# First three batches in other PSUM banks, attention steps regrouped, last-but-one batch transposed by TensorE

**Profiler page.** How to read it: one execution, slowest core, us unless ns; L and a number is a source line. 1 busy time by engine, 2 the same in 40 slices (tenths; PEclk the granted TensorE clock), 3 DMA queues, 4 the chain that set the end, 5 groups by cost and what they waited for, 6 DMA issues and landing times.

```text
span 338.1 us, 5545 instructions
## 1 busy us (share of the span) xinstructions
PE 315.6 (93%) x1811; PEld 242.0 (72%) x1811; DVE 232.1 (69%) x454; ACT 172.6 (51%) x405; POOL 124.8 (37%) x70
## 2 busy tenths in 40 slices
PE   6939879999999999999999999999999999998695
PEld 2727657777777777777778777777877777886384
DVE  6584665859676776859676776868676676857562
ACT  4612337465555547466455547456454647455730
POOL 2650220442709062451709063351808063321130
PEclk9998999999999999999999999999999999999879
DMA  7602225344454546264453545263453634062302
GB/s 262 235 0 78 64 81 152 103 106 153 119 180 71 167 122 171 94 123 141 120 175 71 163 118 177 91 137 130 111 179 72 166 117 118 23 139 91 94 31 95
DMA packets 33020, 40.92 MB, mean 121 GB/s; under 512 B 7551, under 2 KB 15999, under 8 KB 33006
## 3 DMA queue, kind: packets, MB, share of 16 engines
q1 hardware_dynamic: 32862, 40.74, 42.9%
q10 hardware_dynamic: 144, 0.01, 0.0%
HBM read 28.22 MB, written 12.51 MB: 120 GB/s over the span
## 4 chain that ended last, share of the span: by engine, by line
PE 77%; DVE 8%; DMA 7%; ACT 4%; SPq 2%; issue 2%
PE ring_ps L856 37%; PE pv_ps L1017 23%; PE ring_ps L864 4%; PE s_ps L978 4%; PE s_ps L962 4%; PE ring_ps L926 4%; DMA ctx_sb<-ctx_dram 2%; DVE phig L659 2%; DMA kq_st<-shift_dram 2%; ACT v_h L440 2%; DVE v_l L660 2%; DMA shift_dram<-shift 1%; DVE shift L636 1%; DMA kq_st<-kq_dram 1%; DVE x L700 1%
## 5 line engine op out<-in xcount | busy, mean ns | idle before, releaser
L365 POOL TENSOR_TENSOR out_sb<-scaled,x 128x512 f32<-128x512 f32 x30 | 48.2, 1606 | 171.4 <-DVE scaled L711 170.8
L440 ACT CAST v_h<-ring_ps 128x256 fp32r<-128x256 f32 x64 | 23.8, 372 | 83.7 <-PE ring_ps L856 83.7
L445 ACT ACTIVATE probs<-s_ps,shift 128x512 f32<-128x512 f32 x60 | 41.1, 689 | 43.0 <-DVE shift L636 43.0
L659 DVE TENSOR_TENSOR phig<-ring_ps,pack_a 128x256 f32<-128x256 f32 x64 | 27.0, 422 | 46.3 <-ACT v_h L440 46.3
L1017 PE MATMUL pv_ps<-pt_h,v_h 128*128 128x512 f32 x128 | 57.2, 447 | 1.3 <-ACT pt_h L459 1.3
L723 DVE TENSOR_TENSOR pt_l<-pt,pt_h 128x512 fp32r<-128x512 f32 x60 | 44.6, 745 | 11.1 <-ACT pt_h L459 11.1
L1017 PE MATMUL pv_ps<-pt_l,v_h 128*128 128x512 f32 x128 | 52.0, 406 | 0.0
L1017 PE MATMUL pv_ps<-pt_h,v_l 128*128 128x512 f32 x128 | 51.6, 403 | 0.0
L856 PE MATMUL ring_ps<-pgv_wh,ctx_h 128*128 128x512 f32 x128 | 42.5, 413 | 4.4 <-ACT pgv_wh L412 1.6
L360 POOL TENSOR_TENSOR x_l<-x_sb,x_h 128x1024 fp32r<-128x1024 f32 x16 | 38.8, 2424 | 19.9 <-DVE x_h L571 17.2
L856 PE MATMUL ring_ps<-pgv_wl,ctx_h 128*128 128x512 f32 x128 | 40.5, 398 | 0.2 <-DVE pgv_wl L626 0.2
(11 more groups left out here) (101 smaller groups left out, 473.6 us busy)
## 6 DMA issues: line engine op xcount, KB each, us to landing
ctx_sb<-ctx_dram SPq DMA_DIRECT2D x16, 512.0 KB, 5.3
x_sb<-x_dram SPq DMA_DIRECT2D x16, 512.0 KB, 3.5
out_dram<-out_sb SPq DMA_DIRECT2D x32, 256.0 KB, 2.6
kq_st<-kq_dram SPq DMA_DIRECT2D x45, 128.0 KB, 3.2
kq_dram<-kq_parts SPq DMA_DIRECT2D x60, 64.0 KB, 2.1
inv_all<-inv_dram SPq DMA_DIRECT2D x15, 256.0 KB, 4.5
pgv_raw<-w_pgv_dram SPq DMA_DIRECT2D x1, 512.0 KB, 4.7
klast_all<-klast_dram SPq DMA_DIRECT2D x4, 128.0 KB, 2.7
```

The costliest lines, as they stand in the source:

```text
L365: nc.gpsimd.tensor_tensor(out_sb[b.of2()][:, c, :], scaled[:, c, :], x1[b.of4()][:, c, :], ALU.add).then_inc(out_saved, 1)
L440: nc.scalar.copy(v_h[a.of4()][:, j, :], bank(a, f"pgv{j}")[:, PG:]).then_inc(vh_saved, 1)
L445: nc.scalar.activation(probs[:, j, :], s_ps[j][:], ACT.Exp, bias=shift[:, j:j + 1].bitcast(F32), accum_out=rowsum[:, j:j + 1]).then_inc(ex ...
L659: nc.vector.tensor_tensor(phig[:, j, :], src[:, 0:PG], bpg, ALU.add)
```

**Timings so far.**

| what | value |
|---|---|
| time, median of 3 runs | 339.47 us (339.27 to 340.15) |
| profiled execution, its own time / its span | 339.86 us / 338.1 us |
| TensorE busy over the span | 315.6 us (93%) |
| VectorE / ScalarE / GpSimd busy | 232.1 / 172.6 / 124.8 us |
| TensorE busy in 10 to 20, 20 to 30, 30 to 40 us | 8.03, 6.34, 8.34 us |
| TensorE busy in 200 to 220 us | 19.81 us |
| granted TensorE clock in 20 to 30 us, 315 to 320, 320 to 325, 325 to 330 | 0.83, 0.79, 0.53, 1.00 |
| period of one slot in the loop (start of slot 3's second half to slot 4's) | 19.1 us |

**Task.**

```python
# layer 0 (CI = 128): linear attention without softmax, batch norm, residual
g_x = conv1x1(g_w, g_b, ctx).T ; theta_x = conv1x1(theta_w, theta_b, x).T ; phi_x = conv1x1(phi_w, phi_b, ctx)
W = theta_x @ phi_x / 512
y = (W @ g_x).T
x1 = batch_norm(conv1x1(w_w, w_b, y)) + x
# layer 1 (D = 32): softmax attention, residual
q = Wq x1 + bq ; k = Wk ctx + bk ; v = Wv ctx + bv
out = v @ softmax(q.T k, axis=keys).T + x1
```

**Modification.** Batches 0 to 2 get banks of their own for several items (`first_banks`), since `s_ps` and `pv_ps` are not yet in use; slots 0 to 2 are written in another order on every engine, and slot 2 does attention by key block over both output halves. Slots 2 to 5 are written out, the loop starts at slot 6. The weight preparation moves: batch-norm shift to the start of VectorE's list, scaling of `ww` to ScalarE, `save_ww` ahead of theta's low half. In the other slots, attention's first half is cut 5, 4, 3 around `pgv0`, `t1`, `wy` and the scores, where it was 3, 3, 3, 3. At the end, batch 14's normal-orientation exponentials (`probs`) are transposed by TensorE; its shift is no longer sent through DRAM, and its transposed scores and their exponentials are gone.

```diff
+        def first_banks(n):
+            return [dict(pgv0=ring_ps[0], pgv1=ring_ps[1], pgv2=s_ps[2], pgv3=s_ps[3], theta=pv_ps[0], mt=pv_ps[1],
+                         t1=pv_ps[1], wy0=s_ps[2], wy1=s_ps[3], kq=pv_ps[0]),
+                    dict(pgv1=ring_ps[1], theta=pv_ps[1]),
+                    dict(pgv1=pv_ps[0], pgv3=pv_ps[1], wy0=pv_ps[0], wy1=pv_ps[1])][n]
...
+        def turned_bank(n, i):
+            return ring_ps[i % 2] if n == B - 2 or i < 2 else s_ps[i - 2]
+        def turned(n, i):
+            tile = turned_bank(n, i)[:]
+            return tile.rearrange("k (j q) -> k q j", j=NT) if n == B - 2 else tile
+        def in_order(n, tile):
+            return tile.rearrange("k (q j) -> k q j", j=NT) if n == B - 2 else tile
...
         def run_slots(eng, slot, end):
-            slot(Batch(0, 0))
-            slot(Batch(0, 1))
-            with eng.Fori(1, B // 4) as quad:
+            for n in range(6):
+                slot(Batch(0, n))
+            with eng.Fori(2, B // 4) as quad:
...
# SyncE
-                if at_least(s, 1):
+                if at_least(s, 1) and not is_static(s, LAST):
                     stack_shift(s.plus(-1))
...
# ScalarE, end
-                transposed_exponential(b, 0)
-                transposed_exponential(b, 1)
-                last_exponential(0)
-                save_pt_high(b, 0)
...
+                for i in range(NT):
+                    save_turned_high(LAST - 1, i)
+                    last_exponential(i)
+                for i in range(NT):
+                    save_turned_high(LAST, i)
...
# VectorE, start
             batch_norm_scale()
+            nc.vector.tensor_scalar(ww_scale, scale, 1.0 / N, None, ALU.mult).then_inc(ww_scale_done, 1)
+            batch_norm_shift()
...
# VectorE, slot 0
                     save_pgv(s, 2)
-                    scale_ww()
                     save_pgv(s, 3)
+                    save_ww()
+                    query_bias()
                     save_theta_low(s)
                     split_x_high(s.plus(1))
+                    save_pgv(s.plus(1), 0)
+                    save_t1_low(s)
                     split_high(s.plus(2))
-                    save_ww()
-                    query_bias()
-                    batch_norm_shift()
-                    save_t1_low(s)
-                    save_pgv(s.plus(1), 0)
+                    save_pgv(s.plus(1), 1)
                     for h in range(CK):
                         save_x1(s, h)
-                    save_pgv(s.plus(1), 1)
...
# VectorE, other slots
                     else:
+                        save_pt_low(c, 2)
                         save_pgv(s.plus(1), 0)
                         save_t1_low(s)
-                        save_pt_low(c, 2)
                         for h in range(CK):
                             save_x1(s, h)
                         save_pt_low(c, 3)
...
# VectorE, end
-                for j in range(NT):
-                    last_row_max(j)
                 for i in range(NT):
-                    save_pt_low(b, i)
+                    last_row_max(i)
+                    save_turned_low(LAST - 1, i)
...
# TensorE
+            def transpose_probs(n, i):
+                rows = probs if n == LAST - 1 else pt
...
+                for j in range(NT):
+                    done = nc.tensor.transpose(turned_bank(n, i)[:, j * P:(j + 1) * P], rows[:, j, i * P:(i + 1) * P], ident)
+                done.then_inc(turned_ready, 1)
...
# TensorE, slot 0 (slot 1 likewise, with the scores of batch 0 behind wy)
                     product_mt(s)
+                    project_pgv(s.plus(1), 0)
                     product_t1(s)
-                    project_pgv(s.plus(1), 0)
+                    project_pgv(s.plus(1), 1)
                     product_wy(s, 0)
                     product_wy(s, 1)
-                    project_pgv(s.plus(1), 1)
                     project_k(s)
                     project_q(s)
...
+                elif is_static(s, 2):
+                    project_pgv(s, 2)
+                    project_pgv(s, 3)
+                    project_theta(s)
+                    product_mt(s)
+                    project_pgv(s.plus(1), 0)
+                    product_t1(s)
+                    product_wy(s, 0)
+                    product_wy(s, 1)
+                    transposed_scores(c)
+                    project_pgv(s.plus(1), 1)
                     project_k(s)
                     project_q(s)
+                    for i in range(NT):
+                        for h in range(CK):
+                            attend(c, h, range(3 * i, 3 * i + 3))
+                        if i == 0:
+                            scores(b)
                 else:
...
-                    attend(c, 0, range(0, 3))
+                    attend(c, 0, range(0, 5))
...
                         project_pgv(s.plus(1), 0)
                         product_t1(s)
-                        attend(c, 0, range(3, 6))
+                        attend(c, 0, range(5, 9))
                         product_wy(s, 0)
                         product_wy(s, 1)
-                        attend(c, 0, range(6, 9))
                         scores(b)
                         attend(c, 0, range(9, 12))
...
             def end():
                 last_scores()
-                transposed_scores(Batch(0, LAST - 1))
-                for c in range(CK):
-                    attend(Batch(0, LAST - 1), c, range(12))
-                transpose_last_probs()
+                transpose_probs(LAST - 1, 0)
+                transpose_probs(LAST - 1, 1)
+                for i in range(NT):
+                    for c in range(CK):
+                        attend(Batch(0, LAST - 1), c, range(3 * i, 3 * i + 3))
+                    if i < 2:
+                        transpose_probs(LAST - 1, i + 2)
+                for i in range(NT):
+                    transpose_probs(LAST, i)
```

More of the change, by code:

```diff
@@ L70, in xattn_kernel @@
     PG = 2 * CI
-    assert CI == P and N == 512 and PG + C == 512 and REP == NT and B % 4 == 0 and B >= 8
+    assert CI == P and N == 512 and PG + C == 512 and REP == NT and B % 4 == 0 and B >= 12
     x_rows = x.rearrange("b (k p) n -> b p k n", p=P)
@@ L97, in is_static @@
             return isinstance(batch.quad, int) and batch.number() == n
-        def bank(batch, item):
-            if is_static(batch, 0) and item == "pgv1":
-                return ring_ps[1]
-            return ring_ps[0 if item in BANKS[0] else 1]
-        KCOLS, QCOLS, KLAST = slice(0, P), slice(P, 2 * P), slice(2 * P, 3 * P)
[L106 to L111, removed]
+        def first_banks(n):
[3 more added lines that the diff above has]
+                    dict(pgv1=pv_ps[0], pgv3=pv_ps[1], wy0=pv_ps[0], wy1=pv_ps[1])][n]
+        def bank(batch, item):
+            usual = ring_ps[0 if item in BANKS[0] else 1]
+            for n in range(3):
+                if is_static(batch, n):
+                    return first_banks(n).get(item, usual)
+            return usual
+        KCOLS, QCOLS, KLAST = slice(0, P), slice(P, 2 * P), slice(2 * P, 3 * P)
+        def turned_bank(n, i):
[5 more added lines that the diff above has]
+            return tile.rearrange("k (q j) -> k q j", j=NT) if n == B - 2 else tile
         vec = sb("vec", [P, COLS])
@@ L327, in slot @@
                     write_kq(s)
+                if is_static(s, LAST - 1):
+                    write_last_k()
                 if at_least(s, 1):
@@ L331, in slot @@
                     stack_kq(s)
+                if is_static(s, LAST - 1):
+                    spread_last_k()
                 if at_least(s, 1):
@@ L459, in save_pt_high, with save_turned_high @@
                 nc.scalar.copy(pt_h[:, i, :], pt[:, i, :]).then_inc(pth_saved, 1)
-            def save_last_pt_high(i):
-                act.wait_ge(last_pt_ready, i + 1)
-                nc.scalar.copy(pt_h[:, i, :], pt_bank_last(i)[:]).then_inc(pth_saved, 1)
+            def save_turned_high(n, i):
+                act.wait_ge(turned_ready, (n - LAST + 1) * NT + i + 1)
+                nc.scalar.copy(in_order(n, pt_h[:, i, :]), turned(n, i)).then_inc(pth_saved, 1)
             def save_theta_high(a):
@@ L498, in slot @@
                     save_mt(s)
+                    save_v_high(s.plus(1), 0)
                     save_t1_high(s)
-                    save_v_high(s.plus(1), 0)
+                    save_v_high(s.plus(1), 1)
+                    exponential(b, 0)
+                    exponential(b, 1)
+                    save_k_high(s)
+                    save_q_high(s)
+                    exponential(b, 2)
+                    exponential(b, 3)
+                elif is_static(s, 2):
+                    save_v_high(s, 2)
+                    save_v_high(s, 3)
+                    save_theta_high(s)
+                    save_mt(s)
+                    save_v_high(s.plus(1), 0)
+                    save_t1_high(s)
+                    transposed_exponential(c, 0)
+                    save_pt_high(c, 0)
```

(130 more changed lines are left out.)

79 lines of the change are left out of this document (40 added, 39 removed).

**Outcome.** Faster: a run takes 4.4% less time than it did.

The kernel after takes 324.62 us (median of 4 runs, 324.17 to 324.76), against 339.58 us before; the ratio is 0.9555, with a 95% interval of 0.9539 to 0.9572.

What follows compares the result with a forecast made beforehand. The prediction took TensorE to bound the loop, busy 19.81 of 20 us. It summed 6 + 2 + 4.5 = 12.5 us saved, from 339.5 to 327 us, with a range of 321.5 to 333.5 us.

Steps and rivals of the forecast that it cites:

- The start: First slots: free banks and the new VectorE order remove two TensorE waits; 6 us saved.
- TensorE's waits of 1.65 us for ww and 3.66 us before the first wy: Start: late VectorE work causes both; removing them brings batch 0's queries forward by about 5 us.
- the low clock behind them: Start: TensorE's granted clock averages 0.83 over 20 to 30 us; no separate saving given.
- some waits left over: Start: some TensorE waits remain within the 6 us counted as saved; no place or size given.
- The loop: 12 slots: regrouped attention steps cover two stalls, less one new wait; net 2 us saved.
- the waits before pgv0 and wy: Loop, each slot: about 0.3 and 0.4 us of matmul time, nearly all covered by moved attention steps.
- a wait for the last low half of pt: Loop, each slot: new wait of 0.3 to 0.4 us, as pt comes behind both x1 rows on VectorE.
- The end: After the loop: no wait for the shift, four fewer exponentials on ScalarE; 4.5 us saved.
- the last normalisation 3 us earlier: End: batch 15's normalisation ends some 3 us earlier, with batch 14's attention close behind.
- The way to a slower kernel, 342 us: Whole kernel: pt wait outgrows loop gains by 0.5 us, DRAM trips bind, strided reads slow the end; slower 0.04.

**Why the prediction was right, and where its sizes were off.**

The forecast was 327 us, from 6 us saved in the first three slots, 2 us in the loop and 4.5 us at the end; the kernel took 324.62 us, from 339.58 us. The three parts, each undone by itself in the changed kernel, cost 7.7, 2.4 and 4.4 us, together 14.5 of the 15.0 us. So the mechanisms held, and the main cause of the gain is the start: with slots 0 to 2 and the weight work as they were, and the rest new, the kernel takes 332.33 us. That the sizes came so close is in part luck: none of the three terms was worked out from its parts to the end, and within the start and within the end misses offset each other.

**The start (6 us forecast, 7.7 us measured).** The forecast said that TensorE's waits of 1.65 us for ww and 3.66 us before the first wy would go and batch 0's queries would come about 5 us earlier. Both waits are gone, and the query projection starts at 22.37 us, not at 29.47: 7.1 us earlier. Its line in the kernel before:

```profile
29.47 0.62 PE L864 MATMUL ring_ps<-x,pack_b 128*32 128x128 f32 x16
```

That was the term sized too small. The two waits alone make 5.3 us, and the forecast named the low clock behind them but gave it no term of its own: the six matmuls of wy take 2.69 us before (24.58 to 27.27 us) and stand 0.23 us apart after, which makes about 1.3 us. What the forecast had not seen is why VectorE was late. In the kernel before, two of the four batch-norm shift steps, on tiles of 128 x 2, last 1.94 and 2.27 us, and both end when a GpSimd subtraction ends. Timeline of VectorE, then of GpSimd, kernel before:

```profile
18.68 1.94 DVE L596 TENSOR_TENSOR bn<-vec 128x2 f32<-128x2 f32 x1
20.65 2.27 DVE L597 TENSOR_TENSOR bn<-bn 128x2 f32<-128x2 f32 x1
22.95 0.16 DVE L598 TENSOR_TENSOR bn<-bn,vec 128x2 f32<-128x2 f32 x1
```

```profile
17.84 2.76 POOL L360 TENSOR_TENSOR x_l<-x_sb,x_h 128x1024 fp32r<-128x1024 f32 x1 [2.92 <-DVE x_h L571]
20.56 2.35 POOL L354 TENSOR_TENSOR ctx_l<-ctx_sb,ctx_h 128x1024 fp32r<-128x1024 f32 x1
```

The first ends at 20.62 us, with GpSimd at 20.60; the second at 22.92 us, with GpSimd at 22.91; the third meets no GpSimd work and takes 0.16 us. In the kernel after the same steps run before 5.4 us, in 0.15 to 0.16 us each. With free banks and the weight work late again, the first of them took 2.16 us and ended at 19.92 us, with a GpSimd subtraction at 19.91, and the next, with GpSimd idle, took 0.16 us. The Trainium skill (SBUF — State Buffer, "Who interferes with whom") says that a VectorE instruction with two SBUF inputs contends with a GpSimd instruction that reads SBUF; the trace agrees, with 0.16 us against 1.94 and 2.27 us.

Two parts of the change reach these waits, and they overlap. With the weight work alone moved, in the old banks, the kernel took 333.16 us (6.2 us saved). With free banks and the new order of the slots but the weight work late again, it took 326.38 us, only 1.8 us above the changed kernel. Both together are worth 7.7 us, so the two share up to 6.2 - 1.8 = 4.4 us; up to, because in the second run ww came 0.9 us and the batch-norm shift 2.8 us earlier than in the kernel before. The start of batch 0's query projection moves with them (the last two kernels also have the new loop and end):

| kernel | query projection of batch 0 starts, us | waits before t1 and within the first wy, us |
|---|---|---|
| before | 29.47 | 1.65, 3.66 |
| batch-norm shift moved alone | 25.79 | 1.65, 1.34 |
| all weight work moved, old banks | 24.57 | 0.35, 1.34 |
| free banks, weight work late | 24.27 | none, 1.25 |
| after | 22.37 | none, none |

The granted clock is part of that: it averages 0.83 over 20 to 30 us before, behind a stretch in which TensorE is busy 1.34 of 5 us, and 1.00 in every other kernel of the table. From 25 to 30 us the kernel before has 0.72 and the one with the batch-norm shift moved alone 1.00. Windows of the kernel before:

```profile
20.00:25.00 5.00, 1.34 (x5) 0.85 (x5) 4.29 (x7) 0.37 (x1) 2.90 (x2) 0.94 0.00 0
25.00:30.00 5.00, 5.00 (x44) 3.56 (x43) 1.98 (x4) 0.37 (x1) 0.00 (x0) 0.72 0.13 23
```

The forecast also left room for "some waits left over" without saying where. The trace shows 9.4 us won up to slot 3 and 2.4 us given back in slot 3, which the forecast did not see; with the first term too small and this one missing, the sum came out near. In slots 1 and 2 TensorE still waits 0.61, 1.02, 0.76 and 0.55 us, each time for VectorE or ScalarE. In slot 3 theta waits 1.50 us for the low half of x on GpSimd, whose subtraction starts only at 58.81 us. VectorE has the high half ready at 56.71 us, behind the row maxima of batch 1, but GpSimd's list has the output addition of batch 0 ahead of it, and that waits for VectorE's scaling. Timeline of VectorE, then of GpSimd, kernel after:

```profile
56.03 0.68 DVE L615 CAST x_h<-x_sb 128x1024 fp32r<-128x1024 f32 x1
56.72 0.69 DVE L749 TENSOR_TENSOR scaled<-pv_ps,inv_all 128x512 f32<-128x512 f32 x1
```

```profile
57.56 1.29 POOL L384 TENSOR_TENSOR out_sb<-scaled,x 128x512 f32<-128x512 f32 x1 [22.59 <-DVE scaled L749]
58.81 2.82 POOL L379 TENSOR_TENSOR x_l<-x_sb,x_h 128x1024 fp32r<-128x1024 f32 x1
```

What putting the split or the subtraction earlier would bring was not tried.

**The loop (2 us forecast, 2.4 us measured).** The forecast said that the waits before pgv0 and wy, about 0.3 and 0.4 us of matmul time per slot, would nearly go, and that 0.3 to 0.4 us would come back as a wait for the last low half of pt (the transposed exponentials that attention multiplies), which VectorE makes behind both x1 rows. It put the net at 0.17 us per slot, about half of what these terms leave, without a reason. In kind it came so. The wait before pgv0 is gone. That before wy is down only from 0.56 to 0.33 us of weight-load idleness, or from about 0.4 to 0.16 us of matmul time (the matmuls around it stand 0.28 and 0.34 us apart, against 0.23). And TensorE now waits at the last attention step of the first half: the matmuls there stand 148.20 - 147.76 = 0.44 us apart, and 0.34 us to the next, against 0.23 us without a wait, which makes 0.3 us. So the three waits leave 0.2 us or a little more per slot, near the forecast's 0.17. With the old cut of attention the wait for pt is gone, the two others are back, and the kernel takes 327.02 us. The period of a slot is 19.11 us before, 18.91 us with the new cut on the old start, 19.06 us with the old cut on the new start, and 18.78 us after. So a part of the gain, 0.05 to 0.13 us per slot, comes with the new start (or with slots 2 to 5 being written out, which goes with it) and not with the cut. What it is stays open: with the new cut on the old start TensorE has the same waits of 0.33 and 0.47 us as after, and no row names another. The difference grows a few ns at a time, most of it over the projections; the twelve matmuls of pgv2 and pgv3 take 2.81 us in the first two of these kernels and 2.80 and 2.76 us in the others.

**The end (4.5 us forecast, 4.4 us measured).** The forecast said that without the trip of the shift through DRAM and without four exponentials ScalarE's list would be shorter and begin earlier. The first attention matmul of batch 14 stood 317.56 - 312.73 = 4.8 us behind the start of batch 15's scores, and now stands 304.38 - 302.06 = 2.3 us behind. The transposes of batch 15 started 14.2 us behind and now start 9.8 us behind. That is 4.4 us. Timeline of TensorE in the kernel before, batch 15's scores, the first attention matmul and batch 15's transposes:

```profile
312.73 0.97 PE L990 MATMUL s_ps<-klast_all,kq_parts 32*128 32x512 f32 x12
...
317.56 0.47 PE L1017 MATMUL pv_ps<-pt_h,v_h 128*128 128x512 f32 x1 [0.77 <-ACT pt_h L459]
...
326.89 1.04 PE L1001 MATMUL ring_ps<-pack_a,probs 128*128 128x128 f32 x8
```

The parts were sized less well than the sum. The forecast had the last normalisation 3 us earlier and counted 4.5 us without saying where the rest lies. The normalisation ended 11.9 us behind the scores and now ends 9.75 us behind them, which is 2.2 us. The other 2.2 us is TensorE itself: before, batch 14's attention ran on for 2.2 us behind the last normalisation, after 6.8 us at a granted clock of 0.50, and now the transposes follow the normalisation at once. TensorE keeps full clock there, where 315 to 325 us had 0.79 and 0.53. With the old end put back the kernel took 329.05 us, and the clock fell to 0.79 and 0.87 in the two 5 us stretches; 3.4 us of the loss lay behind the scores in that run's trace, so 4.4 us is rather the upper end of what the end by itself is worth there.

**The way to a slower kernel, 342 us,** did not happen. Its 0.5 us in 12 slots make 345.5 us where the start and the end give nothing; how much they were to give, to come to 342, the forecast left out. It needed the new wait for pt to exceed by 0.5 us what the loop gave back (it is 0.3 us and takes back a little over half), trips through DRAM to bind the first slots (TensorE has no wait on a DMA in slots 0 to 2 after), and strided reads of the turned banks to be slow (they are not, see below).

**What to carry to other kernels.**

Look at what a late engine was doing, not only at the wait that names it: a step on 256 numbers that lasts 2 us is waiting for something, and here the cure was to put small set-up steps of VectorE where GpSimd is idle. Two cures for one wait do not add up: alone they were worth 6.2 and up to 5.9 us here, together 7.7, so the second is worth what it gives on top of the first. Check a sum part by part even when it comes out right: the start and the end were near by misses that offset each other. And a regrouping that covers two waits moves slack from somewhere else; follow the next consumer (here the last low half of pt) before counting the gain.

**What the runs showed of the hardware.**

Strided reads of a PSUM bank cost nothing here. In the kernel after, ScalarE's cast of a turned bank of batch 14, with the 512 columns taken in steps of 128, took 0.58 to 0.59 us, and the plain casts of batch 15's turned banks 0.59 to 0.62 us; VectorE's subtractions from the same banks took 0.69 us strided and 0.68 to 0.69 us plain. Turning a 512 x 512 matrix by TensorE took about 0.43 us for each four blocks of 128 x 128 at full clock (batch 15's sixteen, 311.87 to 313.59 us), in place of a trip through DRAM that in the kernel before took from the last row maximum at 310.28 us to the transposed scores at 314.62 us.
